# All x tiles resident at once, the second expert loaded later, and every block transposed by DMA instead of TensorE

## The chip, the cores and the metric

The kernel runs as one program on the 8 cores of a Trainium2 chip. Every core has its own 2048 tokens and its own copy of all weights; the cores do not talk to each other. The time is the device time of the slowest core, in microseconds (us), as the median of the runs. Lower is better.

## The reference

x is (2, 8192, 1024), float32. One layer is computed: x + attention-like recurrence(LN(x)) + mixture of experts(LN(x)).

```python
xn = _layernorm(x, axis=-1)
# recurrence, state of 128, along the sequence
u, sp = xn @ Wi.T + bi, xn @ Ws.T + bs
state = tanh(state @ A.T + u_t @ B.T) + sp_t ;  y_t = state @ C.T ;  out = y @ Wo.T + bo
# experts: E = 8, I = 1024, the 2 best of 8 per token
logits = xn @ router_weight ; top_vals, top_idx = top_k(logits, 2) ; scores = softmax(top_vals)
gate, up = (xn @ gate_up_proj)[..., ::2], [..., 1::2]      # + bias, clipped at 7
act = (up + 1.0) * gate * sigmoid(gate * 1.702)
out = sum over the 2 experts of score * (act @ down_proj + bias)
```

## The kernel before

The constants: `NTC` = 17 tiles of x with 128 tokens each (one of them is a run-in for the recurrence), `NB` = 39 blocks of 128 (token, expert) pairs, `NPS` = 20 pairs of blocks (the last has one), `NCK` = 6 chunks that hold an expert's weights (0 to 3: gate and up, each in two halves of 512 columns; 4 and 5: down). Each chunk k has two slots in SBUF (`chunk(k, 0)`, `chunk(k, 1)`), which the experts use in turn. A chunk is float32 in HBM (128 rows of 18 KB) and is cast to bf16 on the way.

**Start.** SyncE loads the x tiles (`x_load`), DVE takes their moments (`bn_stats`, lines 704 and 705), ACT normalises to bf16 (line 952), PE transposes (line 428), DVE or ACT empties PSUM into `xnT` (lines 721, 958), and PE computes router logits (line 437) and the projections for the recurrence (`project`, `shift_part`). SyncE writes each normalised tile to `xn_rows` in HBM. There are places for 14 tiles (`NXP`); tiles 14, 15 and 16 reuse the places of 0, 1 and 2. GpSimd loads expert 0 into slot 0 on speculation (line 290) and expert 1's first two chunks into slot 1 (line 294).

**Routing.** DVE finds the two best experts per token (lines 737 to 749), PE counts ranks (lines 508 to 515), DVE makes positions, one-hot matrices and, through one more PE product, the token list `tokI` (lines 755 to 797).

**Blocks.** For every pair of blocks j: GpSimd gathers the blocks' rows from `xn_rows` into `xg` by an indirect DMA, PE transposes them (line 533) into the bank `ptr`, DVE copies the bank to `xT` (line 869). PE computes gate and up (line 600, 4 groups of 8 matmuls per block), DVE and ACT compute `act` (lines 873 to 886, 1032), PE transposes `act` (line 542) into the same bank `ptr`, ACT copies it to `aT` (line 1038), and PE computes down (line 618, 2 groups per block) one period later. ACT scales the result into `out` (line 1044), and SyncE stores it to `pair_rows`. PE's order in a period is: gate (half 0), transpose act, up, transpose act, gate (half 1), transpose x, up, transpose x, down of the pair before. After each group of 8 matmuls PE makes one step of the recurrence (`step`), until all 128 are done; each waits for ACT's tanh of the step before.

The weights of later experts come by indirect DMAs (`gap_load`), two for each chunk and period, one for each slot. Most of them have all indices out of range and move nothing; a table `ltI`, which DVE computes from the routing (`keys`, `load_table`), decides in which period a chunk is really loaded. GpSimd issues the loads of chunk k when the last reader of its slot in this period is done.

**End.** When all blocks are stored, GpSimd gathers each token's two rows from `pair_rows` (`rt`), PE sums them with the recurrence's output, DVE adds x and SyncE stores y.

Of the kernel before, what the change touches and what calls it, by code (L numbers as in the profile page):

```python
# [13 lines left out]
DM = 1024  # L14
# [11 lines left out]
NEXP = 8  # L26
# [9 lines left out]
FAR = 4096  # L36
# [3 lines left out]
NXP = 14  # L40
PROJECT = (3, 7, 12)
# [3 lines left out]
CC_TRI, CC_ONE, CC_I128, CC_I39, CC_TT, CC_N = 0, 128, 256, 384, 424, 1672  # L45
CD_C, CD_WO, CD_N = 0, 128, 1152
CF_BS, CF_MASK, CF_EPS, CF_P1, CF_PM = 0, 1, 2, 3, 4
CF_DESC, CF_E1, CF_E0, CF_K43, CF_KT, CF_TRI8, CF_I39, CF_N = 8, 16, 24, 48, 96, 232, 296, 336
# [15 lines left out]

def evac_on_act(tc):
    return tc % 3 == 2
# [19 lines left out]
def build_nc():  # L86
# [17 lines left out]
    with ExitStack() as es:  # L104
# [33 lines left out]
        def chunk(k, sl):  # L138
# [6 lines left out]
                    + [o_tmp, o_tmp + 4096])  # L145
        xt = [at("xt%d" % k, [128, DM], F32, x_places[k % NXP]) for k in range(NTC)]
        xn = [at("xn%d" % k, [128, DM], BF16, x_places[k % NXP]) for k in range(NTC)]
# [5 lines left out]
        cd = at("cd_s", [128, CD_N], BF16, o_xT)  # L153
# [25 lines left out]
        cmp = in_xa("cmp", [128, 2, NPS, 8], F32)  # L179
        geb = in_xa("geb", [128, NB, 8], F32)  # L180
        lt = in_xa("lt", [128, 2, 2 * NPS], F32)
# [8 lines left out]
        in_xg = area(o_xg, NXG * 2048)  # L190
# [17 lines left out]
        stat = sb("stat", [128, 4, 20], F32)  # L208
# [4 lines left out]
        e8 = sb("e8", [128, 16, 8], F32)  # L213
        G6 = sb("G6", [128, NCK, 8], F32)
        G6i = sb("G6i", [128, NCK, 8], I32)
# [12 lines left out]
        lt0 = sb("lt0", [128, 2, 3], F32)  # L228
        lt0I = sb("lt0I", [128, 3], I32)
        m38 = sb("m38", [128, 3, 8], F32)  # L230
        e8i = sb("e8i", [128, 4, 8], I32)
# [12 lines left out]
        tA = [pb[0][:].bitcast(BF16), pb[1][:].bitcast(BF16)]  # L244
        t6 = ptr[:].bitcast(BF16)
        t7 = prec[:].bitcast(BF16)

        s_x = [sem("s_x%d" % k) for k in range(16)]
        s_ca, s_cb, s_cc, s_cd, s_bdo, s_cf = (sem(n) for n in ("s_ca", "s_cb", "s_cc", "s_cd", "s_bdo", "s_cf"))
        s_xs1, s_xs2, s_xsB, s_xsC = sem("s_xs1"), sem("s_xs2"), sem("s_xsB"), sem("s_xsC")  # L250
        s_xg = [sem("s_xg%d" % k) for k in range(NXG)]
        s_spec = [sem("s_spec%d" % k) for k in range(NCK)]
        s_spec1 = [sem("s_spec1_%d" % k) for k in range(2)]
# [11 lines left out]
        s_oh, s_tk, s_tok, s_lt0, s_tab, s_lt = (sem(n) for n in ("s_oh", "s_tk", "s_tok", "s_lt0", "s_tab", "s_lt"))  # L265
        s_rhw, s_mtw, s_tkw = sem("s_rhw"), sem("s_mtw"), sem("s_tkw")
        s_w16, s_wz, s_mwf, s_wfm = sem("s_w16"), sem("s_wz"), sem("s_mwf"), sem("s_wfm")
        s_mst, s_tanh, s_state = sem("s_mst"), sem("s_tanh"), sem("s_state")
        s_xTp, s_xTv, s_aTp, s_aTv = sem("s_xTp"), sem("s_xTv"), sem("s_aTp"), sem("s_aTv")
# [7 lines left out]
        def _(g):  # L277
# [10 lines left out]
            for k in range(NCK):  # L288
                g.wait_ge(s_x[min(9 + k, NXP - 1)], 16)
# [14 lines left out]
            def first_load(k):  # L304
                g.wait_ge(s_spec[k], 16)
                if k < 2:
                    g.wait_ge(s_spec1[k], 16)
                else:
                    g.wait_ge(s_md, k)
                rows_by(chunk(k, 0), d_W[k], lt0I[:, 0:1], s_w[k], top_w)  # L310
                n = 1 if k < 2 else 2
                rows_by(chunk(k, 1), d_W[k], lt0I[:, n:n + 1], s_w[k], top_w)

            def gap_load(k, j):
                g.wait_ge(s_lt, k + 1)
# [5 lines left out]
            for k in range(NCK - 2):  # L321
                first_load(k)
            g.wait_ge(s_xs1, 16)
            g.wait_ge(s_xs2, 16)
            g.wait_ge(s_xsB, 64)
            g.wait_ge(s_xsC, 16 * (NMC - 6))
            g.wait_ge(s_tok, 1)
            gather(0)
            gather(1)
            first_load(4)  # L330
            first_load(5)
            gather(2)
            gather(3)
            for j in range(NPS):
# [3 lines left out]
                for b in blocks_in(j + 2):  # L338
                    if b >= NXG:
                        g.wait_ge(s_xTp, b - NXG + 1)  # L340
# [835 lines left out]
```

## Time and profile before

| | |
|---|---|
| median of 3 runs | 767.87 us (765.98 to 767.94) |
| the profiled execution's own time | 767.87 us |
| its span (slowest core, core 1) | 766.5 us; the other cores 727.8 to 755.5 |
| PE / DVE / ACT / GpSimd busy | 73% / 46% / 28% / 42% of the span |
| DMA queue 0 (GpSimd) / queue 1 (SyncE) | 53.3% / 15.1% of 16 engines' span |
| mean granted TensorE clock, core 1 | 0.903 |

The profile is of one execution. PE is TensorE's matmuls, DVE is VectorE, ACT is ScalarE, POOL is GpSimd, SP is SyncE. An engine's idle time is put down to what released it. The table of 40 slices cuts the span into pieces of 19.2 us. The DMA share is the mean busy share of the core's 16 DMA engines.

### The profile page before, as it was taken

Reading aid. Unit: us, or ns where it says so; the run is one execution under the profiler, and the core shown is the slowest. Engines: PE = TensorE matmul, PEld = TensorE weight load, DVE = VectorE, ACT = ScalarE, POOL = GpSimd, SP = SyncE. Lnnn points to the kernel's source line nnn. Section 1 sums busy time; section 2 is a strip of 40 time slices with the busy share of each in tenths; the row PEclk is TensorE's granted clock in tenths of the full one; section 3 lists DMA queues with packets and bytes.
Section 4 is the critical chain, followed back from the end, with each engine's and each line's share of the span. In section 5 each row is a group of like instructions: output and inputs, shape, how many; then the busy total and the mean of one; then the engine's idle time right before and its main releaser. Section 6 shows DMA issues by size and latency. Waiting matters only on the chain.

```text
span 766.5 us, 12806 instructions; the slowest of 8 cores (727.8 to 766.5 us)
## 1 busy us (share of the span) xinstructions
PE 561.3 (73%) x3224; PEld 275.4 (36%) x3224; DVE 348.8 (46%) x791; ACT 214.4 (28%) x384; POOL 323.5 (42%) x330
## 2 busy tenths in 40 slices
PE   1361362566999998988889998986798999872662
PEld 0340131233444444444444543443443444330220
DVE  3551255485655355355245444634544564410342
ACT  2571241011343333333334432222232322320000
POOL 1000016143556553555455555544454645427630
PEclk9965675598999999999999999999999999896897
DMA  8999886910175597973957998399394161119998
GB/s 197 309 188 186 229 152 90 195 33 13 45 154 115 96 160 153 170 161 60 177 109 152 166 173 158 59 201 176 62 213 105 42 138 28 29 42 264 332 363 356
DMA packets 57295, 115.98 MB, mean 151 GB/s; under 512 B 32464, under 2 KB 32720, under 8 KB 51088
## 3 DMA queue, kind: packets, MB, share of 16 engines
q0 software_dynamic: 42112, 74.89, 53.3%
q1 hardware_dynamic: 14976, 40.11, 15.1%
q8 instruction: 36, 0.59, 0.3%
q14 instruction: 27, 0.22, 0.1%
q10 hardware_dynamic: 144, 0.17, 0.1%
HBM read 602.94 MB, written 22.81 MB: 816 GB/s over the span
## 4 chain that ended last, share of the span: by engine, by line
PE 41%; DMA 20%; DVE 12%; issue 11%; another core or an unknown queue 6%; ACT 4%; SPq 2%; POOL 2%; DVEq 1%; ACTq 0%; POOLq 0%
PE pb L600 18%; PE pb L618 16%; DMA xt<-xm 5%; DMA xn_rows<-xn 4%; DMA wall<-W,ltI 3%; DMA rt<-pair_rows,posi 3%; DMA xr<-xm 3%; PE ptr L542 3%; SPq L368 2%; DVE tmp L874 2%; POOL rt L297 2%; PE ptr L533 2%; DMA xg<-xn_rows,tokI 2%; DVE tmp L880 1%
## 5 line engine op out<-in xcount | busy, mean ns | idle before, releaser
L297 POOL DMA_INDIRECT wall<-W,ltI x228 | 229.2, 1005 | 269.7 <-DVE tmp L874 101.9
L600 PE MATMUL pb<-wall,xT 128*128 x1248 | 297.3, 389 | 18.7 <-DMA wall<-W,ltI 8.0
L600 PEld LDWEIGHTS pb<-wall,xT 128*128 128x128 bf16 x1248 | 120.3, 100 | 154.7 <-issue 38.7
L618 PE MATMUL pb<-wall,aT 128*128 x624 | 144.0, 386 | 4.5 <-ACT aT L1038 1.7
L874 DVE TENSOR_TENSOR tmp<-pb,wall 128x512 bf16<-128x512 f32 x78 | 53.6, 687 | 137.3 <-PE pb L600 106.8
L618 PEld LDWEIGHTS pb<-wall,aT 128*128 128x128 bf16 x624 | 60.3, 99 | 73.1 <-issue 10.8
L1044 ACT ACTIVATE out<-pb,tkw 128x512 bf16<-128x512 f32 x78 | 54.0, 694 | 60.5 <-PE pb L618 53.1
L1028 ACT ACTIVATE gw<-prec 128x64 bf16<-128x64 f32 x96 | 21.5, 224 | 174.3 <-PE prec L565 105.7
L880 DVE TENSOR_TENSOR tmp<-pb,wall 128x512 bf16<-128x512 f32 x78 | 53.3, 684 | 25.2 <-PE pb L600 23.2
L883 DVE TENSOR_TENSOR tmp<-tmp 128x512 bf16<-128x512 bf16 x78 | 32.8, 420 | 65.0 <-ACT tmp L1032 52.1
L1038 ACT COPY aT<-ptr 128x1024 bf16<-128x1024 bf16 x39 | 39.5, 1012 | 79.6 <-PE ptr L542 54.6
L886 DVE SCALAR_TENSOR_TENSOR act<-tmp 128x512 bf16<-128x512 bf16 x78 | 54.2, 695 | 10.5 <-DVE tmp L883 5.7
L1032 ACT ACTIVATE tmp<-tmp 128x512 bf16<-128x512 bf16 x78 | 46.1, 631 | 44.2 <-DVE tmp L875 34.6
L533 PE MATMUL ptr<-ca_s,xg 128*128 128x128 bf16 x312 | 24.5, 223 | 42.0 <-DVE xT L869 18.1
L935 DVE TENSOR_TENSOR yo<-pb,xr 128x512 f32<-128x512 f32 x32 | 20.2, 684 | 61.6 <-issue 33.1
L297 POOL DMA_INDIRECT xg<-xn_rows,tokI x39 | 40.4, 1037 | 13.3 <-issue 10.2
L428 PE MATMUL pb<-ca_s,xn 128*128 128x128 bf16 x136 | 14.9, 276 | 42.0 <-ACT xn L952 41.2
L297 POOL DMA_INDIRECT rt<-pair_rows,posi x32 | 31.9, 998 | 21.8 <-issue 7.8
L533 PEld LDWEIGHTS ptr<-ca_s,xg 128*128 128x128 bf16 x312 | 19.2, 99 | 51.9 <-issue 49.9
L687 PE MATMUL pb<-rt,ca_s 128*128 128x512 bf16 x32 | 13.1, 408 | 29.2 <-DMA rt<-pair_rows,posi 24.5
L704 DVE BATCH_NORM_STATS2 stat<-xt 128x6 f32<-128x512 f32 x17 | 11.7, 691 | 47.2 <-DMA xt<-xm 38.6
L869 DVE COPY xT<-ptr 128x1024 bf16<-128x1024 bf16 x39 | 26.6, 681 | 14.0 <-PE ptr L533 13.6
(172 smaller groups left out, 428.6 us busy)
## 6 DMA issues: line engine op xcount, KB each, us to landing
pair_rows<-out SPq DMA_DIRECT2D x39, 256.0 KB
xt<-xm SPq DMA_DIRECT2D x16, 512.0 KB, 26.0
xr<-xm SPq DMA_DIRECT2D x16, 512.0 KB
y<-yo SPq DMA_DIRECT2D x16, 512.0 KB, 17.0
wall<-W POOLq DMA_DIRECT2D x6, 1152.0 KB, 19.9
xn_rows<-xn SPq DMA_DIRECT2D x16, 256.0 KB, 26.3
wall<-W,ltI POOLq DMA_INDIRECT x228
wall<-W POOLq DMA_DIRECT2D x2, 1024.0 KB, 40.2
```

The costliest lines, as they stand in the source:

```text
L297: g.indirect_dma_start(out=dst, out_offset=None, in_=src, in_offset=bass.IndirectOffsetOnAxis(ap=idx, axis=0), bounds_check=top, oob_is_er ...
L533: ins = t.transpose(t6[:, dc * 128:(dc + 1) * 128], xg[:, b % NXG, dc * 128:(dc + 1) * 128], eye)
L600: ins = t.matmul(bank[:], xT[:, b % 4, dc, :], weights(b, o_w[k], dc), start=(dc == 0), stop=(dc == NDC - 1))
L618: ins = t.matmul(pb[4 + b % 2][:], aT[:, b % 2, fc, :], weights(b, o_w[4 + h], fc), start=(fc == 0), stop=(fc == NDC - 1))
L869: c.inc(v.tensor_copy(xT[:, b % 4], t6.rearrange("p (a b) -> p a b", a=NDC)), s_xTv)
L874: c.after(c.inc(v.tensor_tensor(gg, pb[b % 2][:], bias(b, 2 * h), ALU.add), s_gr))
L880: c.after(c.inc(v.tensor_tensor(uu, pb[2 + b % 2][:], bias(b, 2 * h + 1), ALU.add), s_ur))
L883: then(v.tensor_tensor(tt, gg, sg, ALU.mult))
L886: ins = v.scalar_tensor_tensor(act[:, b % 4, h * 512:(h + 1) * 512], uu, 1.0, tt, ALU.add, ALU.mult)
L1032: c.inc(a.activation(tmp[:, 4 * (b % 2) + 2, :], tmp[:, 4 * (b % 2), :], ACT.Sigmoid, scale=ALPHA), s_sg)
L1038: c.inc(a.copy(aT[:, b % 2], t6.rearrange("p (a b) -> p a b", a=NDC)), s_aTv)
L1044: c.inc(a.activation(out[:, b % NOUT, h * 512:(h + 1) * 512], pb[4 + b % 2][:], ACT.Copy, scale=tkw[:, b:b + 1]), s_o)
```

## The change

Four things change together.

1. **Places.** All 17 x tiles have a place of their own; the three new ones lie in `xT` and `xg`, which the start does not use yet. SyncE issues all 17 loads ahead of the first store. The LayerNorm's small operations are done for two tiles at a time, four PSUM banks take transposed tiles where two did, and the projections of the 512-token groups come after the last tile.
2. **The second expert.** Slot 1 is no longer filled ahead of the first block (unless the second expert begins with block 1); its chunks are loaded by `gap_load` in the first two periods, by the tables.
3. **The tables.** All six are made by one comparison on 8 partitions and one matmul, instead of six times six DVE operations on 128 partitions. The product of the weight column moves from period 0 to period 1.
4. **Transpositions.** The gathered rows and `act` are transposed by `dma_start_transpose` on SyncE's queue, SBUF to SBUF, [128, 1024] bf16 each. PE's transpositions of them, DVE's `x_evac` and ACT's `act_evac` are gone.

The core of the diff:

```diff
-            def x_transposes(b):
...
-            def act_transposes(b):
...
+            def turn(b):
+                s.wait_ge(s_xg[b % NXG], 16 * (b // NXG + 1))
+                if b >= 4:
+                    s.wait_ge(s_mu, nth(b - 4, 1))
+                else:
+                    s.wait_ge(s_tok, 1)
+                s.dma_start_transpose(xT[:, b % 4], xg[:, b % NXG, :]).then_inc(s_xTd[b % 4], 16)
+
+            def turn_act(b):
+                s.wait_ge(s_act, b + 1)
+                if b >= 2:
+                    s.wait_ge(s_mdn, nth(b - 2, 1))
+                s.dma_start_transpose(aT[:, b % 2], act[:, b % 4, :]).then_inc(s_aTd[b % 2], 16)
...
+            for b in range(4):
+                turn(b)
+            for j in range(NPS + 1):
+                for b in blocks_in(j - 1):
+                    store(b)
+                for b in blocks_in(j):
+                    turn_act(b)
+                for b in blocks_in(j + 2):
+                    turn(b)
...
                     if k == 0:
-                        t.wait_ge(s_xTv, b + 1)
+                        t.wait_ge(s_xTd[b % 4], 16 * (b // 4 + 1))
...
                     if h == 0:
-                        t.wait_ge(s_aTv, b + 1)
+                        t.wait_ge(s_aTd[b % 2], 16 * (b // 2 + 1))
...
-            g.wait_ge(s_xTh, 12)
-            g.wait_ge(s_xsB, 64)
-            for k in range(2):
-                g.dma_start(chunk(k, 1), d_W[k][128:256, :]).then_inc(s_spec1[k], 16)
...
-            for tc in range(NXP):
-                x_load(tc)
-            xn_store(1)
-            xn_store(2)
-            s.wait_ge(s_xTh, 1)
-            x_load(14)
...
+            for tc in range(NTC):
+                s.dma_start(xt[tc][:], x_srcs[tc]).then_inc(s_x[tc], 16)
...
+                if j == 0:
+                    t.wait_ge(s_eq, 1)
+                    t.matmul(pb[5][:, 0:2 * NCK * NPS], cc[0:8, CC_EM:CC_EM + 128], eq8[:],
+                             start=True, stop=True).then_inc(s_mlt, 1)
```

SyncE's queue at the change from the start to the blocks, as it was (`pair_rows` is the store of finished blocks):

```order
L373 DMA xn_rows<-xn_76 128x1024
L373 DMA xn_rows<-xn_77 128x1024
L392 DMA pair_rows<-out 128x1024 x39
L398 DMA xr<-xm 128x1024 x8
L404 DMA y<-yo 128x1024
```

and as it is now, for the first three periods:

```order
L381 DMA_TRANSPOSE xT<-xg 128x8x128 x4
L387 DMA_TRANSPOSE aT<-act 128x8x128 x2
L381 DMA_TRANSPOSE xT<-xg 128x8x128 x2
L391 DMA pair_rows<-out 128x1024 x2
L387 DMA_TRANSPOSE aT<-act 128x8x128 x2
L381 DMA_TRANSPOSE xT<-xg 128x8x128 x2
L391 DMA pair_rows<-out 128x1024 x2
L387 DMA_TRANSPOSE aT<-act 128x8x128 x2
```

Four transposing DMAs a period stand in the queue that held two stores, and each store now stands behind the transpositions of the period before it.

GpSimd's queue ahead of the first block, before (`lt0I` is the first table of indices, `ltI` the one for the gaps):

```order
L290 DMA wall<-W 128x4608 x4
L290 DMA wall<-W 128x4096 x2
L294 DMA wall<-W 128x4608 x2
L297 DMA wall<-W,lt0I 128x4608 x8
L297 DMA xg<-xn_rows,tokI 128x1024 x2
L297 DMA wall<-W,lt0I 128x4096 x4
L297 DMA xg<-xn_rows,tokI 128x1024 x2
L297 DMA wall<-W,ltI 128x4608 x2
```

and now:

```order
L299 DMA wall<-W 128x4608 x4
L299 DMA wall<-W 128x4096 x2
L302 DMA wall<-W,lt0I 128x4608 x4
L302 DMA xg<-xn_rows,tokI 128x1024 x2
L302 DMA wall<-W,lt0I 128x4608 x4
L302 DMA xg<-xn_rows,tokI 128x1024 x2
L302 DMA wall<-W,lt0I 128x4096 x4
L302 DMA wall<-W,ltI 128x4608 x2
```

The two plain loads are gone, and the first gather stands behind four indirect loads where it stood behind eight; those for slot 1 now have their indices out of range for most routings.

PE at the end of the start, from the last tile's transposition to the ranks, before (L452 and L460 are a projection, L508 the first product of the ranks, L437 logits):

```order
L428 MATMUL pb<-ca_s,xn_77 128x128 x8
L437 MATMUL pb<-ca_s,xnT_81 128x8 x16
L452 MATMUL pb<-xnT_80,cb_s 128x512 x8
L460 MATMUL pb<-xnT_80,BWiT 128x512 x8
L508 MATMUL pb<-Mb,cc_s 128x128
```

and now (L463 and L471 are a projection, L446 logits, L519 the ranks):

```order
L437 MATMUL pb<-ca_s,xn_77 128x128 x8
L446 MATMUL pb<-ca_s,xnT_81 128x8 x32
L463 MATMUL pb<-xnT_78,cb_s 128x512 x8
L471 MATMUL pb<-xnT_78,BWiT 128x512 x8
L480 MATMUL pb<-SPb,ca_s 128x512
L463 MATMUL pb<-xnT_79,cb_s 128x512 x8
L471 MATMUL pb<-xnT_79,BWiT 128x512 x8
L519 MATMUL pb<-Mb,cc_s 128x128
```

Two projections stand between the last logits and the ranks where one stood; the others moved behind the ranks.

## Rows read from the trace of the kernel before

**Rows 1.** The page: engine busy us; DMA share in 40 slices, in tenths.
```profile
PE 561.3 (73%) x3224; PEld 275.4 (36%) x3224; DVE 348.8 (46%) x791; ACT 214.4 (28%) x384; POOL 323.5 (42%) x330
...
DMA  8999886910175597973957998399394161119998
```
**Rows 2.** Stretches of core 1: length, busy us by engine, PE clock, DMA share, GB/s.
```profile
145.00:687.00 542.00, 477.52 (x2672) 231.29 (x2672) 270.44 (x570) 165.99 (x324) 267.38 (x264) 0.97 0.60 116
...
687.00:767.00 80.00, 34.55 (x129) 12.17 (x127) 20.24 (x32) 0.69 (x1) 31.92 (x32) 0.81 0.93 318
```
**Rows 3.** The chain that ended last: start us, us, what.
```profile
53.23 35.76 DMA xt<-xm
```
**Rows 4.** DVE's timeline: start us, us, engine, line, operation.
```profile
9.59 0.69 DVE L704 BATCH_NORM_STATS2 stat<-xt 128x6 f32<-128x512 f32 x1 [0.30 <-DMA xt<-xm]
...
53.65 0.68 DVE L704 BATCH_NORM_STATS2 stat<-xt 128x6 f32<-128x512 f32 x1
...
91.62 0.68 DVE L704 BATCH_NORM_STATS2 stat<-xt 128x6 f32<-128x512 f32 x1
...
125.88 0.18 DVE L797 TENSOR_SCALAR tokI<-tok 128x39 int32<-128x39 f32 x1
...
150.51 0.48 DVE L841 TENSOR_TENSOR cmp<-key,cf_s 128x320 f32<-128x320 f32 x1
...
153.06 0.69 DVE L874 TENSOR_TENSOR tmp<-pb,wall 128x512 bf16<-128x512 f32 x1
```
**Rows 5.** GpSimd's timeline around the first gather.
```profile
122.71 1.03 POOL L297 DMA_INDIRECT wall<-W,lt0I  x1 [0.27 <-issue]
126.83 1.09 POOL L297 DMA_INDIRECT xg<-xn_rows,tokI  x1 [3.10 <-DVE tokI L797]
```
**Rows 6.** PE's timeline: start us, us, operation, count, [idle before it <- releaser].
```profile
141.23 1.01 PE L533 MATMUL ptr<-ca_s,xg 128*128 128x128 bf16 x8 [17.42 <-DMA xg<-xn_rows,tokI]
...
144.91 3.57 PE L600 MATMUL pb<-wall,xT 128*128 x8 [0.72 <-issue]
...
170.91 0.61 PE L533 MATMUL ptr<-ca_s,xg 128*128 128x128 bf16 x8 [2.22 <-DVE xT L869]
...
181.14 3.29 PE L600 MATMUL pb<-wall,xT 128*128 x8 [6.94 <-DVE xT L869]
...
588.26 3.62 PE L600 MATMUL pb<-wall,xT 128*128 x16
591.72 0.61 PE L542 MATMUL ptr<-ca_s,act 128*128 128x128 bf16 x8
592.16 3.62 PE L600 MATMUL pb<-wall,xT 128*128 x16
...
604.52 0.61 PE L533 MATMUL ptr<-ca_s,xg 128*128 128x128 bf16 x8 [0.94 <-DVE xT L869]
604.96 7.07 PE L618 MATMUL pb<-wall,aT 128*128 x32
611.87 3.62 PE L600 MATMUL pb<-wall,xT 128*128 x16
```
**Rows 7.** DMA from 181 to 659 us: packets by size; queues.
```profile
DMA packets 37978, 59.20 MB, mean 124 GB/s; under 512 B 26855, under 2 KB 26855, under 8 KB 33322
...
q0 software_dynamic: 33031, 49.65, 59.1%
q1 hardware_dynamic: 4899, 8.92, 5.1%
```
**Rows 8.** DMA from 640 to 690 us, queue 0: packets, MB, share.
```profile
q0 software_dynamic: 2448, 0.01, 2.2%
```
**Rows 9.** Waits: engine, operation, releaser: us in total, times, longest.
```profile
PE ptr L533 <- DVE xT L869: 18.1, 15, 2.7
...
PE pb L600 <- DMA wall<-W,ltI: 8.0, 3, 4.4
...
PE ptr L542 <- ACT aT L1038: 3.6, 1, 3.6
```

More of the change, by code:

```diff
@@ L35 @@
 SLOT = 4608
-FAR = 4096
 NXG = 6
@@ L62, in after, with tiles_in, stats_of @@
         self.engine.wait_ge(mark[0], mark[1])
+def tiles_in(p):
+    return [tc for tc in (2 * p - 1, 2 * p) if 0 <= tc < NTC and 0 <= p]
+def stats_of(stat, p):
+    first = 2 * p % 8
+    return stat[:, 1:2, :] if p == 0 else stat[:, first:first + 2, :]
 def evac_on_act(tc):
-    return tc % 3 == 2
+    return tc % 5 not in (0, 2) and tc < NTC - 1 or tc == NTC - 2
 def evac_count(tc):
@@ L320, in _ @@
             g.wait_ge(s_lt0, 1)
[L321 to L324, printed above, removed]
             g.wait_ge(s_xsB, 64)
-            g.wait_ge(s_xsC, 16 * (NMC - 6))
+            first_load(0)
+            first_load(1)
+            g.wait_ge(s_xsC, 16 * (NMC - 4))
             g.wait_ge(s_tok, 1)
@@ L329, in _ @@
             gather(1)
+            first_load(2)
+            first_load(3)
+            gather(2)
+            gather(3)
             first_load(4)
             first_load(5)
-            gather(2)
-            gather(3)
+            g.wait_ge(s_lt, 1)
             for j in range(NPS):
@@ L630, in _ @@
                 before = blocks_in(j - 1)
-                after = blocks_in(j + 1)
                 if j < NPS:
                     gate_up(j, 0, 0)
-                if before:
-                    act_transposes(before[0])
                 if j < NPS:
@@ L720, in evac @@
                     dst = xnT[g][:, :, j * 128:(j + 1) * 128]
[L721 to L729 removed]
+                c.inc(v.tensor_copy(dst, tA[tc % 4].rearrange("p (a b) -> p a b", a=NDC)), s_evd)
+            for p in range(NTP + 2):
+                for tc in tiles_in(p):
+                    moments(tc)
+                if 1 <= p <= NTP:
+                    scales(p - 1)
+                for tc in tiles_in(p - 2):
+                    if not evac_on_act(tc):
+                        evac(tc)
             def bc3(ap, n, axis):
@@ L985, in D_of @@
                     c.inc(a.activation(dst, src, ACT.Identity, bias=Bbi[:]), s_D)
-            for col in range(NTC + 2):
-                if col < NTC:
-                    std(col)
-                if 1 <= col <= NTC:
-                    normalise(col - 1)
-                if 3 <= col and evac_on_act(col - 3):
-                    evac(col - 3)
-                if col == 5:
+            for p in range(NTP + 3):
+                if p < NTP:
+                    std(p)
+                for tc in tiles_in(p - 1):
+                    normalise(tc)
+                for tc in tiles_in(p - 3):
+                    if evac_on_act(tc):
+                        evac(tc)
+                if p == 3:
                     for h in range(2):
```

356 lines of the change are left out of this document (143 added, 213 removed).

## The prediction

> **What bounds the kernel now.** I read the page first: PE is busy for 73% of the span, and the DMA engines stand at 8 or 9 tenths only in the first seven slices, in stretches of the middle and in the last four [rows 1]. So there are three stages with three limits. The table of stretches divides them: from 145 to 687 us PE is busy 477.5 of 542 us at a granted clock of 0.97, and DMA at 0.60 of its time; from 687 on DMA is at 0.93 and PE only takes the last gathered rows [rows 2]. That last stage (80 us) runs the same instructions after the change, and I keep it as it is.
>
> The chain that ended last tells what sets the start: it is DMA, above all 35.76 us of waiting for loads of xt [rows 3]. DVE's timeline shows it tile by tile: it starts on tile 13 at 53.65 and on the last tile at 91.62, since tiles 14 to 16 have to wait for a place [rows 4]. Then come the logits, the ranks and, at 125.88, the token list; the gather is issued at 126.83, PE's first transposition of it starts at 141.23 and the first matmul of a block at 144.91 [rows 4 to 6].
>
> In the block stage PE sets the pace. One period (two blocks) from 588.26 to 611.87 is 23.6 us. It holds 96 matmuls of 512 columns, which 32 in 6.91 us (604.96 to 611.87) put at 0.216 us each, 20.7 us in all; the rest is four groups of eight transpositions at 0.45 us (591.72 to 592.16) and 0.94 us of waiting until DVE has emptied the only bank for transposed blocks [rows 6].
>
> **The change, part by part.** *Places for all x tiles.* The spacing of DVE's tiles 1 to 13 was (53.65 - 9.59)/12 = 3.7 us with projections between them, which now come later; so the last tile is read near 61 instead of 91.62: -31 us [rows 4]. Behind it PE now does two projections of 512 columns before the ranks where it did one; one more is 16 matmuls, 3.5 us at 0.216 and twice that at half the clock, with an eviction by ACT between: +6 us, an estimate. Tokens come near 101 instead of 125.88.
>
> *The second expert in the gaps.* The gather's 14.4 us (126.83 to 141.23) was time in one queue behind the weights issued up to 122.71 [rows 5, 6]. What one chunk of weights costs comes from the DMA rows of 181 to 659 us: queue 0 took 59.1% of 16 engines times 478 us, 4520 us of engine time. The empty packets are cheap: between 640 and 690 us 2448 of them took 2.2% of 800 us, 7.2 ns each; so 26855 make 190 us. The gathers (some 9 MB, at the 22.8 GB/s of queue 1, which moved 1.8 KB a packet in 80 ns) make 390 us. The 3940 us left, over 37978 - 33322 = 4656 packets of 8 KB or more, are 0.85 us each, eight an engine, so 6.8 us a chunk [rows 7, 8]. Six such chunks (two of them plain loads, four gathered) leave the start. With the queue free I take 3 us for the gather (its 256 KB are a quarter of a chunk's time): -11 us. The six chunks, 41 us of DMA, now lie in the first two periods.
>
> *Turning the rows at the start.* PE's two transpositions and evictions, 141.23 to 144.91, become one transposing DMA: 3 to 4 us if it goes well. No change. The first block matmul then comes at about 108: **-37 us**.
>
> *The tables.* The first period lasts from 144.91 to 181.14, 36.2 us for eight groups that need 14, since DVE computes six tables, 2.5 us each (the first from 150.51 to 153.06), between the gates, and PE waits 2.22 and 6.94 us behind that for xT [rows 4, 6]. A one-matmul version replaces them, and the product of the weights column moves to the next period. DVE is left with 3.1 us per half block; I take 21 us for this period: **-15 us**.
>
> *No transpositions on PE.* 76 groups at 0.45 us make 34 us; the waits of PE's transpositions for xT are 18.1 us, of which some 3 stand in the terms above, and those for aT 3.6: **-53 us** [rows 6, 9]. ACT and DVE lose 39 copies each; neither is the bound (270 and 166 us busy of 542 [rows 2]), so nothing for these. On PE the recurrence's steps need ACT's tanh inside 1.7 us; they keep their group each.
>
> *78 transposing DMAs of 256 KB.* The trace has none. Their data has 256-byte pieces (128 elements of two bytes): 64 pieces an engine at 7.2 ns for the packet and 11 ns for the bytes make 1.2 us; a plain store of 256 KB, 144 packets, cost a share of 5.1% for 34 of them, 0.72 us each [rows 7, 8]. That is the lower bound. If the turned side is written in 32-byte pieces (16 elements), it is 512 pieces at 8.6 ns: 4.4 us. If one DMA engine does the whole block, 256 KB at 22.8 GB/s are 11.5 us. I take 1.2 us, the value nearest to the rows of plain copies, and keep both others. Then the DMA work of the block stage is 325 (0.60 of 542) + 41 + 94 = 460 us, in a stage that PE would finish in 542 - 15 - 53 = 474. It is no longer hidden everywhere: already now PE waits 8.0 us for weights [rows 2, 9]. An engine at 97% with bursts of three chunks a period costs something: I take **+20 us** (bounds 0 and 50). aT itself is issued when the down products before it are out and is due after the next eight groups, 14 us later, so two turns in a row may take 7 us each before PE waits. At the end the last block's turn stands on the path: **+2 us**.
>
> The Trainium skill, "DMA: Bandwidth & Descriptors", section "Latency and other measured facts", has a transposing DMA at 261 GB/s, an estimate of 1.0 us for 256 KB, which would give 672 to 685 us. No row here shows one.
>
> **Sum.** The profiled execution's own time is 767.87 us with a span of 766.5, and it is also the median of the runs. 767.9 - 37 - 15 - 53 + 20 + 2 = **685 us**.
>
> **The rivals.**
> - *A, the forecast* (0.45): from 658 (no DMA wait, and the start 7 us better still) to 706.
> - *B, turned activations late behind weights* (0.22). A 0.85 us weight packet against a small piece: if each engine alternates between the two queues packet by packet, a turn of 64 pieces cannot end before the chunks queued beside it. Two down chunks, 13.6 us, are issued just ahead of the turn of act, due in 14. That is 3 to 5 us late in each of some 15 periods with loads (36 chunks in this stretch): 665 + 60 = 725 us; range 706 to 766. For it: the packet sizes [rows 7]. Against: a period's loads are only 8 packets an engine each. The Trainium skill, "DMA: Bandwidth & Descriptors", section "Queues, rings and completion order", says that an engine goes round its queues by packets; the trace alone doesn't decide it.
> - *C, the DMA engines become the bound, and it ends slower* (0.23). With 4.4 us a turn the block stage has 325 + 41 + 343 = 709 us of DMA: 108 + 709 + 80 + 1 = 898 us. The point from which it decides: 108 + 366 + 78t + 81 = 768 at t = 2.7 us a turn. For it: DMA is at 0.60 before anything is added [rows 2]. Against: plain copies are at 0.72.
> - *D, a turn runs block by block at one engine's speed* (0.10): 78 turns of 11.5 us in one queue are 897 us, and with start and end 1086 us. Nothing in the trace speaks for it except that no turn is in it. The Trainium skill, "VectorE: DVE Perf Modes", section "The three transpose paths", gives 1309 ns for a 128x128 block by DMA; eight in a row would be an estimate of 10.5 us and a kernel of about 1000 us.
>
> **How the numbers follow.** A and nearly all of B are faster: 0.64. Slower are D and all but the edge of C: 0.33. Within 0.3%, which is about what a measurement of this kernel can tell from no change, 0.03, where B and C meet. The time is that of A, 685; A's own range is 658 to 706. The range for 8 in 10 reaches from 658 to C's price, 900, since C is a bound of the unknown cost; D stays outside.
>
> **What would show it.** In the changed kernel's profile: DVE's last tile near 61 us and the first block matmul near 108; the first period near 21 us; late periods (588.26 to 611.87 before) of 20.7 to 22 us with no idle PE; DMA's share of the block stage at 0.9 or more; a turn of act that lands within 7 us of its issue. The prediction is wrong if PE's idle time before the down products is released by aT's transposing DMA in most periods, or if the sync queue's rows show turns one after another without a gap for the whole stage; then the period is four turns long, and turn time divided by four tells which of C and D it is.

## The result: slower by a tenth, and the profile after

The changed kernel takes 869.49 us (median of 12 runs, 844.71 to 951.18), the kernel before 768.02 us (12 runs, 765.92 to 830.09). The ratio is 1.102, 95% interval 1.094 to 1.111. My forecast was 685 us. The time is inside the range I gave, but on the other side of the kernel before, and not for a reason that I had given for the range's upper end.

In many runs, the profiled one of the changed kernel (880.26 us) among them, some cores are held back at a lower granted clock, and in the kernel before the cores of one die as a rule need some 20 us more than those of the other, so every ratio is of the undisturbed runs alone (and not the quotient of the medians), and without a ratio I take the lowest time of each kernel, or the cores of the better die.

The page of the changed kernel, core 3: engine busy us, DMA share in 40 slices, then packets and bytes (MB) of the two large DMA queues with their share of 16 engines.

```profile
PE 554.4 (63%) x2601; PEld 249.7 (28%) x2601; DVE 308.0 (35%) x692; ACT 178.7 (20%) x342; POOL 324.1 (37%) x328
...
DMA  8999348999979779699989597999986957732989
...
q0 software_dynamic: 41824, 74.92, 52.7%
q1 hardware_dynamic: 97344, 60.57, 35.2%
...
L590 PE MATMUL pb<-wall,xT 128*128 x1248 | 303.6, 400 | 67.3 <-DMA xT<-xg 36.2
L609 PE MATMUL pb<-wall,aT 128*128 x624 | 162.4, 420 | 149.8 <-DMA aT<-act 148.5
```

The last two rows are the matmuls of gate and up (L590) and of down (L609): busy us, mean ns of one, idle time before them. In the kernel before, on core 1, they were:

```profile
L600 PE MATMUL pb<-wall,xT 128*128 x1248 | 297.3, 389 | 18.7 <-DMA wall<-W,ltI 8.0
...
L618 PE MATMUL pb<-wall,aT 128*128 x624 | 144.0, 386 | 4.5 <-ACT aT L1038 1.7
```

PE does less than before (2601 matmuls against 3224, since 624 transpositions are gone), but is busy for 63% of a longer span, against 73% [rows 1]. The same 1872 matmuls take 466.0 us instead of 441.3, at a mean granted clock of the core of 0.843 instead of 0.903; a row below shows matmuls at the lower clock behind a long wait. Queue 1 had 14976 packets before and has 82368 more now: 1056 for each of the 78 turns, 66 an engine. So the pieces are the 256-byte ones I had assumed. Their price is not: queue 1 took 15.1% of 766.5 us before, 115.7 us of each engine, and takes 309.3 now, so 2.5 us a turn instead of 1.2 on this core. It differs by core, from 1.6 us on core 1 (31.0% of 772.2 us) to 2.7 on core 6 (37.3% of 865.2).

Who waits, in the same core (total us, times, longest):

```profile
PE pb L609 <- DMA aT<-act: 148.5, 13, 27.1
...
PE pb L590 <- DMA xT<-xg: 36.2, 4, 16.6
...
PE pb L590 <- DMA wall<-W,ltI: 20.1, 5, 7.9
...
DVE ohb L770 <- DMA xn_rows<-xn: 10.5, 1, 10.5
```

PE waits 205 us for DMAs, where its waits for turned rows and weights were some 30 us before [rows 9]. The largest is the one my prediction named as its refutation: before the down products (L609) for aT, here 13 times in 20 periods. It stands on all eight cores (54.4 to 148.5 us), beside 15.2 to 90.9 us for xT. PE's timeline shows the size of one such wait, and how the stage begins:

```profile
115.62 3.41 PE L590 MATMUL pb<-wall,xT 128*128 x8 [9.29 <-DMA xT<-xg]
...
145.18 3.57 PE L590 MATMUL pb<-wall,xT 128*128 x8 [7.92 <-DMA wall<-W,ltI]
...
149.04 2.09 PE L590 MATMUL pb<-wall,xT 128*128 x8
...
199.40 3.57 PE L609 MATMUL pb<-wall,aT 128*128 x8 [27.06 <-DMA aT<-act]
...
223.72 1.86 PE L590 MATMUL pb<-wall,xT 128*128 x4 [16.61 <-DMA xT<-xg]
```

The first block matmul came at 144.91 before and comes at 115.62 now. The 36.2 us that I had called the first period, 144.91 to 181.14, are nine groups and not eight: the eight of the first period and the first of the second, whose own start is 172.06. Up to the same tenth group the changed kernel needs 33.4 us, 115.62 to 149.04 [rows 6]. Up to here the change gains 32 us. Then come the waits. Behind the one of 27.06 us eight matmuls take 3.57 us, at a granted clock of 0.50 (the level of 1.2 GHz), where they take 1.89 at full clock. The sync queue's rows show what a turn lives through: time of issue, and how long the queue needed to pass two of them on.

```profile
140.10 24.90 SPq L387 DMA_TRANSPOSE aT<-act  x2
165.19 43.98 SPq L381 DMA_TRANSPOSE xT<-xg  x2
...
233.14 2.60 SPq L381 DMA_TRANSPOSE xT<-xg  x2
```

Two turns pass in 2.6 us when no weights are under way, and in 25 to 44 us beside weights. The DMA rows of two stretches tell that this has two forms. From 148 to 160 us (packets, MB, share of 16 engines):

```profile
q0 software_dynamic: 373, 1.96, 97.9%
q1 hardware_dynamic: 373, 0.10, 4.9%
```

Queue 0 keeps the engines busy (213 of its packets are rows of weights, 160 the four-byte ones of left-out rows), and the turns get exactly one packet for each of its own: 373 and 373. From 172 to 184 us:

```profile
q1 hardware_dynamic: 547, 0.13, 93.0%
q0 software_dynamic: 124, 0.29, 63.8%
```

Here both queues crawl. A packet of queue 1 takes 0.33 us on the average (93.0% of 192 us over 547) instead of about 0.02; half of the 256-byte ones still take 0.03, the longest 1.4. And 0.42 MB move in 12 us where 2.06 did. The two shares come to 157%, so packets' times overlap here, and a share is no longer a measure of work. On this core the crawl goes on until about 232 us. Of stretches of 12 us in which the 256-byte packets average over 0.1 us this core has nine, the others one to eight.

### The profile page after: what moved, and what is told of

Same layout as the page of the kernel before. It is cut to its first block, busy times and chain, and to the rows that moved or that the text cites. A ratio compares the mean times of both kernels' runs of the same rounds, so it can differ in the third digit from the quotient of the medians.

```text
span 878.7 us, 11106 instructions; the slowest of 8 cores (772.2 to 878.7 us)
## 1 busy us (share of the span) xinstructions
PE 554.4 (63%) x2601; PEld 249.7 (28%) x2601; DVE 308.0 (35%) x692; ACT 178.7 (20%) x342; POOL 324.1 (37%) x328
## 4 chain that ended last, share of the span: by engine, by line
PE 36%; DMA 32%; another core or an unknown queue 12%; issue 7%; SPq 6%; ACT 3%; POOL 2%; DVE 1%; DVEq 0%; ACTq 0%; POOLq 0%
DMA aT<-act 24%; PE pb L609 16%; PE pb L590 16%; SPq L373 3%; DMA xT<-xg 3%; DMA xt<-xm 3%; SPq L387 2%; DMA wall<-W,ltI 2%; ACT out L1004 1%; POOL rt L302 1%; ACT xn L919 1%; DMA rt<-pair_rows,posi 1%; PE prec L557 1%; PE pb L672 1%
## 5 line engine op out<-in xcount | busy, mean ns | idle before, releaser
L590 PE MATMUL pb<-wall,xT 128*128 x1248 | 303.6, 400 | 67.3 <-DMA xT<-xg 36.2
L609 PE MATMUL pb<-wall,aT 128*128 x624 | 162.4, 420 | 149.8 <-DMA aT<-act 148.5
L590 PEld LDWEIGHTS pb<-wall,xT 128*128 128x128 bf16 x1248 | 123.4, 102 | 221.4 <-issue 102.5
L609 PEld LDWEIGHTS pb<-wall,aT 128*128 128x128 bf16 x624 | 64.1, 105 | 236.6 <-issue 181.5
L858 DVE TENSOR_TENSOR tmp<-tmp 128x512 bf16<-128x512 bf16 x78 | 32.8, 420 | 26.5 <-ACT tmp L998 18.9
L302 POOL DMA_INDIRECT wall<-W,lt0I x12 | 13.1, 1096 | 52.4 <-DMA xn_rows<-xn 49.4
L850 DVE TENSOR_SCALAR tmp<-tmp 128x512 bf16<-128x512 bf16 x78 | 24.1, 309 | 8.3
L856 DVE TENSOR_SCALAR tmp<-tmp 128x512 bf16<-128x512 bf16 x78 | 23.4, 300 | 8.7 <-issue 0.5
L994 ACT ACTIVATE G<-prec 128x64 bf16<-128x64 f32 x32 | 14.5, 452 | 55.7 <-PE prec L557 34.3
L437 PE MATMUL pb<-ca_s,xn 128*128 128x128 bf16 x72 | 9.1, 307 | 26.1 <-ACT xn L919 26.1
L666 PE MATMUL pb<-WoCT,sT 128*128 128x512 bf16 x32 | 14.2, 444 | 17.1 <-DVE yo L902 14.1
L557 PE MATMUL prec<-gw,ca_s 128*128 128x64 bf16 x96 | 19.3, 201 | 7.7 <-ACT gw L994 7.7
## 6 DMA issues: line engine op xcount, KB each, us to landing
xt<-xm SPq DMA_DIRECT2D x16, 512.0 KB, 22.7
wall<-W POOLq DMA_DIRECT2D x4, 1152.0 KB, 23.9
```

Of the source, the lines that this page charges most:

```text
L302: g.indirect_dma_start(out=dst, out_offset=None, in_=src, in_offset=bass.IndirectOffsetOnAxis(ap=idx, axis=0), bounds_check=top, oob_is_er ...
L557: ins = t.matmul(prec[:, j * NCH:(j + 1) * NCH], sAT, g, start=False, stop=True, skip_group_check=True)
L590: ins = t.matmul(bank[:], xT[:, b % 4, dc, :], weights(b, o_w[k], dc), start=(dc == 0), stop=(dc == NDC - 1))
L609: ins = t.matmul(pb[4 + b % 2][:], aT[:, b % 2, fc, :], weights(b, o_w[4 + h], fc), start=(fc == 0), stop=(fc == NDC - 1))
L858: then(v.tensor_tensor(tt, gg, sg, ALU.mult))
L994: c.inc(a.activation(dst, prec[:, j * NCH:(j + 1) * NCH], ACT.Tanh), s_tanh)
```

## Experiments

**Four parts of the loss (e1 to e4, one chip).** e1 puts both transpositions back on PE and keeps all else. Its core (the SyncE turns are dropped):

```
+            def x_transposes(b):
+                ...
+                for dc in range(NDC):
+                    ins = t.transpose(t6[:, dc * 128:(dc + 1) * 128], xg[:, b % NXG, dc * 128:(dc + 1) * 128], eye)
+                ins.then_inc(s_xTp, 1)
+            def act_transposes(b):
+                ...
```

> The changed kernel with the transpositions of rows and activations back on TensorE and their copies back on VectorE and ScalarE; places, second expert and tables stay changed. All theories: the other three parts are a gain of the start and of the first period, so 715 to 735 us (the changed kernel's first block matmul came at 115.6 us against 144.9, and its first period ends near 137 apart from a wait for weights). If this one is above 768, the turns are not what made the changed kernel slow.

Measured: 747.4 us (743.82 to 811.57), ratio to before 0.975 (0.965 to 0.985). That is 12 us past the range I had given, but the rest of the change is a gain; all of the loss and more comes with the turns.

e2 and e3 keep the turns' places, sizes, queue and semaphores, but copy instead of turning (so blocks are multiplied untransposed, in e2 the first 128 columns eight times):

```
-                s.dma_start_transpose(aT[:, b % 2], act[:, b % 4, :]).then_inc(s_aTd[b % 2], 16)
+                s.dma_start(aT[:, b % 2], act[:, b % 4, 0:128].unsqueeze(1).to_broadcast([128, NDC, 128]))   # e2
+                s.dma_start(aT[:, b % 2].rearrange("p a b -> p (a b)"), act[:, b % 4, :])                    # e3
```

> Every transposing DMA is a plain DMA of the same 256 KB in 1024 pieces of 256 bytes (it copies the first 128 columns eight times and transposes nothing, so the numbers are other than the reference's). Theory 'packets in turn' (a small packet waits for one 0.85 us weight packet on its engine, whatever it does with its data): about as slow as the changed kernel, 830 to 880 us. Theory 'crossbar' (only a transposing DMA holds the engines together, and the weights crawl with it): the slowness goes, 680 to 720 us.

> The same with 128 pieces of 2 KB (a plain copy, nothing is transposed). Both theories: fast, 680 to 715 us, since there are only 8 pieces an engine. If this is slow too, more DMA traffic of any kind is what costs.

Measured: e2 802.07 us (797.04 to 807.05), ratio 1.046 (1.037 to 1.054); e3 751.82 us (746.16 to 811.96). Both theories missed: e2 lies between their ranges, e3 above that of both. The waits of PE on the slowest core of each, e2 first:

```profile
PE pb L609 <- DMA aT<-act: 73.1, 12, 16.2
PE pb L590 <- DMA wall<-W,ltI: 28.3, 8, 5.3
```

and e3:

```profile
PE pb L590 <- DMA wall<-W,ltI: 24.6, 12, 4.0
...
PE pb L609 <- DMA wall<-W,ltI: 10.9, 6, 3.3
PE pb L609 <- DMA aT<-act: 9.8, 4, 4.2
```

By the lowest times, 743.8 (e1), 746.2 (e3), 797.0 (e2) and 844.7 (the changed kernel), the loss against e1 splits into three. Copies of 2 KB instead of PE's transpositions: +2 us. What PE no longer does is lost again: on core 1 of each, from the tenth group to the last down product, both take 482 us. In e3 35 us of transpositions are gone, but PE waits 54 us for DMAs where it waited 28, and its matmuls are 18 us slower (mean granted clock 0.95 against 0.98). Pieces of 256 B instead of 2 KB: +51. Turning instead of copying the same pieces: +48 (this last between chips; by the ratios to before it is 5.6%, 43 us). The crawl goes with the turning: in e2 no core has a stretch of 12 us with over 0.1 us for a 256-byte packet, and the mean of one is 0.019 to 0.020 us on the eight cores, against 0.025 to 0.039 in the changed kernel.

e4 keeps the turns and takes away what they meet: every load of weights in the gaps leaves its rows out, so that later experts use the weights of the first two.

```
-                c.inc(v.tensor_scalar(ltI[:], pb[5][:, 0:2 * NCK * NPS], 128.0, cf[:, CF_PM:CF_PM + 1],
+                c.inc(v.tensor_scalar(ltI[:], pb[5][:, 0:2 * NCK * NPS], 0.0, 20000.0,
```

> The changed kernel with its transposing DMAs, but all weight loads of the block stage have their indices out of range (both slots are filled once at the start, so later experts are computed with the weights of experts 0 and 1). Theories 'packets in turn' and 'crossbar': a turn alone takes 1.2 to 1.5 us, periods of 21 to 22.5 us, 650 to 680 us in all with a later start. Theory 'a turn is dear by itself': periods stay above 30 us, over 780 us.

Measured: 757.23 us (740.74 to 780.33). The spans of the profiled run are 655.8 to 661.2 us on the better die and 717.3 to 739.2 on the other, whose ACT and DVE show waits of several us that the trace puts down to nothing on the core; I read the better one. Only its cores are near the 650 to 680 us that I had expected. Core 1, first matmuls of the first four periods:

```profile
145.10 3.57 PE L590 MATMUL pb<-wall,xT 128*128 x8 [38.67 <-DMA xT<-xg]
...
162.26 1.89 PE L590 MATMUL pb<-wall,xT 128*128 x8
...
186.21 1.89 PE L590 MATMUL pb<-wall,xT 128*128 x8
...
207.53 1.89 PE L590 MATMUL pb<-wall,xT 128*128 x8
```

The late start is this kernel's own: it loads both slots at once, and the first turns stand behind them. The first period takes 17.2 us, and from the third on a period takes 21.3 with all four turns in it. Without weights beside them the turns are hidden on this die, as the forecast had it.

**e8: what PE's transpositions cost by themselves.** e1 with e4's edit (wrong weights from the third expert on, as there).

> Both transpositions back on PE, and the weights of the block stage loaded once at its start (the later experts' loads leave every row out, so wrong weights are used from then on). It shows what PE's transpositions cost when nothing waits for weights. If they cost their 2.65 us a period (53 us), the undisturbed die needs 700 to 715 us where the turned kernel without weights needed 656 to 661; if PE's work was hidden, the two are equal. Then e1 less this run is what the weights cost with PE's transpositions: 0 to 25 us.

Measured: 731.48 us (725.06 to 732.48); better die 676.3 to 683.1 us. Core 5:

```profile
195.21 1.89 PE L606 MATMUL pb<-wall,xT 128*128 x8
...
219.24 1.89 PE L606 MATMUL pb<-wall,xT 128*128 x8
```

24.0 us a period here, 23.6 in the one after it, against 21.3: about 2.5 us in each of some 20 periods, 50 us. The spans differ by only 20, since e4 starts 26 us later; I had not counted that, and so e8 lies below the 700 to 715 us that I had expected. So the saving on PE is real on the better die, and it is what is lost again in e3. On the other die it does not show: over 17 periods both kernels take 25.7 us each (e4 core 5, 197.1 to 634.5 us; e8 core 1, 176.8 to 613.9).

**Only one of the two turned (e6, e7).** Gathered rows by DMA and activations by PE, and the other way round; the edits are the two halves of e1.

> The changed kernel with only the gathered rows turned by DMA; the activations go through PE and ScalarE as before. Theory late (only the activations' turns hurt, which are wanted within a period, while the rows have two periods in hand): about as the kernel with both on PE less half of PE's transpositions, 725 to 750 us. Theory M (every turn also slows the weights and itself, by tens of us where weights are in flight): waits for the weights and for xT stay, 780 to 830 us.

> The changed kernel with only the activations turned by DMA; the gathered rows go through PE and VectorE. Theory late: nearly all of the loss remains, 840 to 870 us. Theory M: half of the turns, so about half of the extra time over 747 us, 790 to 830 us, with waits for aT of 60 us or more and for xT none.

Measured: e6 810.35 us (788.82 to 834.97), e7 831.77 us (816.78 to 871.65); before on that chip 763.44 at the lowest. By lowest times e6 is 45 us over e1 and e7 73; the sum, 118, is near the 101 of both together (the three are from different chips). e6 is in the range of theory M, e7 at its edge, with no wait for xT. So lateness of the activations alone is not it: the rows cost 45 us too. They have less in hand than the two periods I had said, since a turn of rows waits for the up products of the block four before it: about 28 us, an estimate from the down products, 7 us, and one period of 21.3. e6's slowest core tells how it costs:

```profile
PE pb L597 <- DMA wall<-W,ltI: 47.8, 7, 24.1
...
PE pb L597 <- DMA xT<-xg: 25.8, 3, 9.6
```

They hold up the weights (24.1 us once) and are late themselves.

**e5: turns and weights with nothing else.** A program of DMAs only, in phases: four chunks of weights, two turns, or both.

```
PH = [("f32", None, 0), (None, "turn", 2), (None, "p256", 2), (None, "p2k", 2),
      ("f32", "turn", 2), ("f32", "p256", 2), ("f32", "p2k", 2), ...]
```

> Not the layer: phases one behind another that move data only, each begun when the last has landed. Four chunks of weights (128 rows of 18 KB, turned to 9 KB on the way, as in the kernel), alone or together with two or four turns of 256 KB that SyncE issues behind the first chunk; the turns as transposing DMAs, as plain copies of 256-byte pieces, or of 2-KB pieces; the chunks also cut into pieces of 256 B and of 1 KB, and from a copy in DRAM that is bfloat16 already. Theory M (transposing DMAs and weights slow each other): four chunks alone some 27 us, two turns alone 2.8 us, and together well over their sum of 30 us, 45 us or more; the same chunks with plain 256-byte pieces at most 32 us. Theory P (small packets only take turns with 0.85-us packets, weights keep their rate): 28 to 30 us together in both, and two turns beside chunks cut into 1-KB pieces land within 6 us, since each of their packets then waits 0.1 us. Under M they stay slow beside small pieces too. If the type change on the way is what collides, the bfloat16 chunks go with the turns at the sum of both.

GpSimd's rows on core 1 at the borders of the first six phases (a memset marks the start of a phase; the last row begins the seventh):

```profile
57.53 0.98 POOL L304 DMA_INDIRECT wall<-W,idx  x1 [14.95 <-DMA wb<-wall]
...
90.59 0.10 POOL L326 MEMSET mark<- 128x1 f32 x1 [28.30 <-DMA wall<-W,idx]
95.46 0.10 POOL L326 MEMSET mark<- 128x1 f32 x1 [4.77 <-DMA xT<-act]
...
103.93 0.98 POOL L304 DMA_INDIRECT wall<-W,idx  x1 [3.86 <-DMA xT<-act]
...
139.44 0.98 POOL L304 DMA_INDIRECT wall<-W,idx  x1 [30.75 <-DMA xT<-act]
...
173.77 0.98 POOL L304 DMA_INDIRECT wall<-W,idx  x1 [29.57 <-DMA xT<-act]
```

Four chunks take 33.1 us, 8 us each where I had 6.8; two turns alone 4.9 us with issue and landing; both together 35.5; the same with plain 256-byte copies 34.3. So the sum of the work is nearly kept: theory M, in the form in which any turn slows the weights, falls here. But in the phase of both, a turn lands only when the weights are in, and a plain copy of the same pieces no sooner; first the median landing of the two turns, then of the two copies:

```profile
xT<-act SPq DMA_TRANSPOSE x2, 31.7
```

```profile
xT<-act SPq DMA_DIRECT2D x2, 256.0 KB, 31.7
```

and from 115 to 127 us the two queues move packet for packet:

```profile
q0 software_dynamic: 235, 1.93, 100.2%
q1 hardware_dynamic: 237, 0.06, 3.7%
```

As 2-KB pieces the two copies landed after 17.4 us, and beside weights cut into 1-KB pieces, 0.11 us each, two turns after 16.6 us (I had expected 6, as if one packet's wait were all of it). That is the mechanism of the +51: a turn has 66 packets an engine, each waits for one of weights of some 0.8 us, so it ends when 66 of those have passed or, as here, when there are no more. The Trainium skill says in "DMA: Bandwidth & Descriptors", section "Queues, rings and completion order", that an engine goes round its queues by packets; the trace agrees, 235 to 237.

One phase did not keep the sum. Beside four chunks read as bfloat16 (16.5 us alone, median of the cores) two turns took 23.9 us, up to 29.2, with stretches in which packets of 256 B took over 0.1 us.

**e9: which mixes crawl.** More phases of the same kind, with four turns or four plain copies.

> Not the layer: again phases of DMAs alone, each begun when the last has landed, with four turns or plain copies of 256-byte pieces by SyncE beside what GpSimd issues. In e5 the turns beside 18-KB rows took strict turns with them and did not slow them, but beside rows that were bfloat16 already (packets half as long) several cores crawled for about 10 us. Theory crawl-by-write: a transposing DMA that runs fast while other packets write SBUF makes both crawl (a mean of over 100 ns for its 256-byte packets instead of 20 to 30, under 0.8 MB moved in 8 us); then the eight bfloat16 chunks with four turns crawl on most cores and take over 50 us where alone they need 32, while with plain 256-byte pieces they need under 40; gathers of 2-KB rows with turns crawl as well, and copies from DRAM to DRAM, which write no SBUF, do not. Theory crawl-by-chance: e5's stretch was a passing disturbance; no phase with turns is more than 10% longer than the same with plain pieces. Left-out rows between the chunks (empty packets) let a turn run on: under the first theory these phases crawl too, under the second they last as long as four chunks and the turns, 38 to 40 us.

Medians over the eight cores, us from mark to mark:

| beside | alone | with 4 turns | with 4 plain copies |
|---|---|---|---|
| nothing | - | 9.2 | - |
| 8 bfloat16 chunks | 32.8 | 44.8, again 47.7 | 35.5 |
| 12 gathers of 2-KB rows | - | 26.4 | 23.9 |
| 8 copies DRAM to DRAM | - | 32.9 (22.7 to 43.0) | 24.2 |
| 4 weight chunks, left-out loads between | - | 37.4, again 34.1 | - |
| 4 weight chunks, gathers between | - | 39.6, again 38.2 | - |
| 6 weight chunks | - | 48.0 | - |
| 4 weight chunks (two turns, two stores) | - | 34.9 | - |

Core 3, eight bfloat16 chunks: 210 to 218 us with turns,

```profile
q1 hardware_dynamic: 518, 0.13, 122.7%
q0 software_dynamic: 88, 0.72, 21.4%
```

and 234 to 242 us with plain copies of the same pieces:

```profile
q0 software_dynamic: 318, 2.64, 95.4%
q1 hardware_dynamic: 317, 0.08, 4.5%
```

0.30 us a packet on the average against 0.018, and a quarter of the weights' bytes. So the crawl is no passing disturbance: it came back in both phases of this mix, though not on every core (35.0 and 36.6 us on two in the first, 35.5 on one in the second), and never with plain copies. With 44.8 and 47.7 us they stayed under the 50 I had expected. The other half of my theory fell: copies from DRAM to DRAM, which write no SBUF, crawl as well (up to 0.47 us a packet in 8 us, on cores 1 and 6), and the phases with left-out rows do not. I found nothing that the two mixes that crawl share and the others lack; and in the changed kernel it comes beside float32 weights too, so the phases with those still miss something that the kernel has.

**e10: one chunk at a time.** The changed kernel, GpSimd waiting before each load for the one before:

```
+            last = [5, 1]
             def gap_load(k, j):
+                g.wait_ge(s_w[last[0]], 32 * last[1])
+                last[:] = k, j + 1
                 for sl in range(2):
```

> The changed kernel, in which GpSimd waits before each load of weights in the gaps until the load before it has landed, so that at most one chunk of 8 packets an engine is under way and a turn finds at most 8 packets to alternate with before it runs alone. Theory queue (a turn is late because it takes one packet for one with everything that is queued): the waits for aT fall from 54 to 150 us a core to under 50, those for weights rise, since nothing is queued behind a chunk, and the whole comes to 790 to 840 us. Theory rate (the turns are late because there is too much DMA work in all, whatever its order): the waits for aT stay near 100 us, those for weights come on top, over 880 us.

Measured: 1076.44 us (1062.59 to 1078.66), ratio 1.406 (1.381 to 1.431). PE's waits on the slowest core:

```profile
PE pb L594 <- DMA wall<-W,ltI: 246.7, 52, 15.2
PE pb L613 <- DMA wall<-W,ltI: 83.7, 29, 7.8
...
PE pb L613 <- DMA aT<-act: 5.0, 1, 5.0
```

The waits for aT are gone on every core (4.8 to 5.2 us, once), as the theory of the queue says: with one chunk in its way a turn is in time. The time is 240 us past the range of that theory, and in the range of its rival, but not for the rival's reason: PE waits 330 us for weights. GpSimd issues 114 pairs of loads, most with all rows left out, and I had not counted that each pair now costs a full round trip (on core 0 it waited 101 times, 519 us). How long a turn takes can be counted by its 1024 packets of 256 bytes: the last one ended at most 10.8 us after the issue of a turn of act in e10, on any core, while in the changed kernel 12 to 17 of each core's 39 needed over 14 us, up to 48. So with one chunk queued the turns are in time. The crawl is nearly gone too (at most one stretch of 12 us on a core), and less is moved per us, so the run doesn't tell how much of the lateness was depth and how much crawl or load; e5's 31.7 against 17.4 us shows the depth by itself. It is no remedy.

**The start, and a faster kernel (e11, e12).** The same alternation explains a miss at the start. In e1 the 16 stores of xn (2-KB pieces) landed after 34.1 us (median of the page), and from 58 to 70 us on core 1 queue 0 and 1 moved 218 and 222 packets: each store packet behind one of the first expert's weights. So e11 holds five of those six chunks until the stores are in, e12 three:

```
                 g.wait_ge(s_x[min(13 + k, NTC - 1)], 16)
+                if k == 1:                                    # e12: k == 3
+                    g.wait_ge(s_xsB, 64)
+                    g.wait_ge(s_xsC, 16 * (NMC - 4))
```

> e1 (both transpositions on PE, the rest of the change kept) with one edit ahead of the blocks: of the six plain loads of the first expert's weights only the first is issued at once, and the other five wait until the rows of xn are stored. In e1 from 46 to 88 us each engine takes one 2-KB packet of the stores (0.09 us) for one of the weights (0.8 us), so the last store lands near 95 us, and VectorE waits 10.5 us for it. Theory queue: with one chunk in the way the stores land by 70 us, VectorE's wait goes, and the first matmul of a block comes at 106 to 109 us instead of 117; the five chunks then need 7 us each and are in by about 105 us, so the whole gains 6 to 11 us on e1, 737 to 742 us. Rival: the weights become the late part, PE waits at the second to fourth chunk of the first period, and the time is that of e1 or 5 us more.

> The same with three chunks issued at once and three held until the stores have landed. Theory queue: the stores alternate with 24 packets of weights an engine, some 20 us, and then run on as xn comes; they land by 75 us, as in e11 VectorE no longer waits, and the weights are in earlier than there: equal to e11 within 4 us. If the stores' lateness has another cause than the packets in their way, both kernels give e1's 747 us.

Measured: e11 733.17 us (729.67 to 811.56), ratio 0.959 (0.954 to 0.965); e12 735.39 us (729.92 to 798.98), ratio 0.965 (0.957 to 0.972). DVE and PE on core 1, in e1:

```profile
97.33 1.46 DVE L797 TENSOR_TENSOR ohb<-cc_s,bF 128x1248 bf16<-128x1248 bf16 x1 [11.37 <-DMA xn_rows<-xn]
```

```profile
116.90 3.46 PE L606 MATMUL pb<-wall,xT 128*128 x8 [0.45 <-issue]
```

and in e11:

```profile
86.47 1.46 DVE L800 TENSOR_TENSOR ohb<-cc_s,bF 128x1248 bf16<-128x1248 bf16 x1 [0.31 <-DVE pF L795]
```

```profile
107.76 3.17 PE L609 MATMUL pb<-wall,xT 128*128 x8 [0.45 <-issue]
```

The first matmul of a block comes 9 us earlier and the lowest time is 14 us lower, but between two chips: the kernel before was 6 us faster on e11's at its lowest, so more than the 9 us is not shown. e11 and e12 are equal within 4 us, as expected, and both beat both kernels.

## Why the prediction was wrong, step by step

- *The first block matmul at 108, -37 us.* It came at 115.62, -29 us. DVE began its last tile at 52.87 us, earlier than the 61 I had (by my own spacing of 3.7 us it should have read 65, three tiles after 53.65). What I left out are the stores of xn, late behind the weights by packets: VectorE waited 10.5 us for them. e11 shows the term: without it 107.76.
- *The tables, -15 us.* I had read 144.91 to 181.14 as eight groups, and they are nine. Up to the tenth group it went from 36.2 to 33.4 us, -3; the first period by itself (to 172.06 before, to 145.18 now) went from 27.2 to 29.6. The tables do their part (17.2 us in e4, and 19.1 to the tenth group); PE waited 7.92 us for the second expert's weights, which the change had moved into this stretch.
- *No transpositions on PE, -53 us.* Right on the better die: e4 and e8 differ by 2.5 us a period, some 50 us. On the other they don't differ.
- *A turn at 1.2 us of each engine, bounds 0.72 and 4.4.* Right for what I had reasoned with, plain pieces: e2's queue 1 took 26.6% of 795.5 us, 211.6, which is 1.23 us a copy over the 115.7 before; e3's 2-KB copies come to 0.68. A real turn took 1.38 us alone (in e5 two of them, 2112 packets, were 50.2% of a stretch of 5.5 us) but 2.5 us on the average of the slowest core (1.6 to 2.7 by core). The Trainium skill, "Advanced Engine Details and Errata", section "X-Bar Transpose (TRN2)", says that transposing DMAs are as fast as regular ones. Alone they are (4.9 us against 4.5 for two); beside other queues the runs contradict it, 844.7 against 797.0 us. Rival D fell: a turn alone landed in 3.3 us, so eight blocks don't pass one after another at the 1309 ns that the Trainium skill, "VectorE: DVE Perf Modes", section "The three transpose paths", gives for one.
- **The step that failed:** "An engine at 97% with bursts of three chunks a period costs something: I take +20 us (bounds 0 and 50)". PE's waits for DMAs were 205 us on the slowest core. Even with plain 2-KB copies, my lower bound for a turn, nothing is left of what PE saved (e3 against e1): on core 1 26 us went to longer waits for DMAs and 18 to matmuls at a lower clock. That second cost, 25 us in the changed kernel (466.0 against 441.3), stands in no term of my sum. At a load of 97% an average says nothing about when a given transfer lands; I had 460 us of work in 474 and called the rest small.
- *Rival B, turned activations late behind weights.* It had the mechanism, packets taking turns, and a price of 3 to 5 us in 15 periods. Its mistake is in what I set against it: "a period's loads are only 8 packets an engine each". A turn needs 66 packets to pass, so it waits for everything that is queued, up to six chunks of 8 us; the waits were up to 16.2 us with plain pieces (73.1 us in all in e2) and up to 27.1 with real turns (37.1 on core 6). And I had it for the activations alone; e6 shows that rows with over a period in hand are late too, and hold up weights.
- *Rival C, the DMA engines as the bound, ending slower.* Its break-even was 2.7 us a turn, and 2.5 was reached, though not by 32-byte pieces: by the crawl, which none of my cases had. So it is luck that the time lies inside my range: the upper end, 900, was the price of pieces that the kernel doesn't have. DMA's share of the block stage was 0.90 on core 3 and 0.83 on core 1, but overlapping packets of the crawl are in it.

The profiled run is 195 us over my 685. The start and the stretch to the tenth group are 20 of them (149.04 where my terms give 129). PE's waits for DMAs behind that are 188 us where I had 28 (20 and the 8.0 of before), so 160 more; slower matmuls are 25; and the end, from the last down product on, is 11 shorter than I had. What makes a transposing DMA and its neighbour crawl stays open: e5 and e9 show with which mixes it happens, and that copies of the same pieces don't do it.

## What to carry to other kernels

Count a transfer's packets on each engine (here 66), not its bytes: beside a queue with large packets it needs as many of those packets to pass, so it may land only when that queue runs dry, whatever its own size. Before moving work from an engine to DMA, ask what else is queued when it is issued and when it is due; near a full load price the wait from that queue, not from the average, and add what PE loses at the lower clock behind a long wait. Small stores that something waits for want to be issued before bulk loads, or the loads held until they are in.

## What the runs showed of the hardware

- Two queues on the same engines took turns by packets in stretches where both had work and neither crawled: 373 and 373, 235 and 237, 318 and 317.
- A transposing DMA of 128x1024 bfloat16 is cheap alone (1.38 us of each engine) and hidden where no bulk loads run (21.3-us periods on the better die of e4).
- Beside other DMAs it can make both queues crawl: 0.30 to 0.47 us for a 256-byte packet on the average of 8 to 12 us instead of 0.02, eight bfloat16 chunks 44.8 and 47.7 us instead of 32.8. Plain copies of the same pieces never did (35.5 us).
- After PE had waited 27 us, eight matmuls took 3.57 us at a granted clock of 0.50, where they take 1.89 at full clock.
